# Maxima of two heads from two partition halves, with 64-row matmuls, in an attention and expert kernel on eight cores

## What was changed

The latent is kept twice, in rows 0 to 63 of `latS` and in rows 64 to 127 of `latR`, each with the row of ones and zeros in its other half. Queries of even rounds stay in rows 0 to 63 of `q_sb`, those of odd rounds go to rows 64 to 127. A max pass step now handles half of the queries of a pair of rounds: two matmuls of 64 rows, one from each partition half, follow each other into the two banks of one `pw`, and VectorE takes the two maxima in one instruction. The max pass leads by four rounds in place of three. Maxima of a pair are reduced, transposed, copied and moved together at even steps. Scores of odd rounds use `latR`.

```diff
-LEAD = 3
+LEAD = 4
@@ def q_step(m):
-    return -2 if m == 1 else 2 * m - 5
+    return -3 if m == 1 else 2 * m - 5
@@ def second_job(s):
-    if -3 <= s <= -1:
-        return ("a", s + 4)
+    if -4 <= s <= -2:
+        return ("a", s + 5)
@@ TensorE, max pass
-                        j, kh, hb = kp // 4, kp // 2 % 2, kp % 2
-                        k0 = kh * 1024 + hb * 512
+                        ra, j, kc = r2 // 2 * 2, r2 % 2 * 2 + kp // 8, kp // 2 % 4
                         n = SLOT[("max", s, kp // 2)]
-                        if hb == 0:
+                        if kp % 2 == 0:
                             free_slot(n)
-                        mm = t.matmul(pw[n % 2][:, hb * 512:(hb + 1) * 512], q_sb[:, r2 % 8, j * 128:(j + 1) * 128],
-                                      latZ[batch(r2)][:, k0:k0 + 512], start=True, stop=True)
-                        if hb == 1:
-                            mm.then_inc(s_p1, 1)
+                            t.matmul(pw[n % 2][:, 0:512], q_sb[0:64, ra % 8, j * 128:(j + 1) * 128],
+                                     latS[batch(r2)][0:64, kc * 512:(kc + 1) * 512], start=True, stop=True)
+                            t.matmul(pw[n % 2][:, 512:1024], q_sb[64:128, (ra + 1) % 8, j * 128:(j + 1) * 128],
+                                     latR[batch(r2)][64:128, kc * 512:(kc + 1) * 512], start=True,
+                                     stop=True).then_inc(s_p1, 1)
@@ TensorE, turning the maxima
-                        if s >= -2 and s + 2 < NR:
-                            t.wait_ge(s_neg, s + 3)
-                            t.transpose(psb[6 + (s + 1) % 2][:, 0:128], neg_sb[:, s % 2, :],
-                                        id_sb[:, :]).then_inc(s_tt, 1)
+                        if s % 2 == 0 and -2 <= s < NR - 2:
+                            t.wait_ge(s_neg, (s + 2) // 2 + 1)
+                            for h in range(2):
+                                mm = t.transpose(psb[6 + (s + 1) % 2][:, h * 128:(h + 1) * 128], neg_sb[:, h, :],
+                                                 id_sb[:, :])
+                            mm.then_inc(s_tt, 1)
@@ TensorE, scores
-                        t.matmul(ps[n % 2], latS[batch(s)][:, kp * 128:(kp + 1) * 128], q_sb[:, s % 8, :], start=True,
+                        lat = latS[batch(s)] if s % 2 == 0 else latR[batch(s)]
+                        t.matmul(ps[n % 2], lat[:, kp * 128:(kp + 1) * 128], q_sb[:, s % 8, :], start=True,
                                  stop=True).then_inc(s_s, 1)
@@ VectorE, maxima
-                        v.reduce_max(mx_sb[:, r2 % 2, j // 2, j % 2:j % 2 + 1], pw[n % 2],
-                                     axis=AX.X).then_inc(s_p1v, 1)
+                        v.reduce_max(mx_sb[:, r2 // 2 % 2, :, r2 % 2 * 2 + j // 4, j % 4],
+                                     pw[n % 2].rearrange("p (h k) -> p h k", h=2), axis=AX.X).then_inc(s_p1v, 1)
...
-                if r2 < NR:
+                if r2 < NR and r2 % 2 == 1:
                     v.wait_ge(s_p1v, DVE_AT[SLOT[("max", s, 7)]])
-                    v.reduce_max(neg_sb[:, r2 % 2, 0:4], mx_sb[:, r2 % 2, :, :], axis=AX.X,
+                    v.reduce_max(neg_sb[:, :, 0:4], mx_sb[:, r2 // 2 % 2, :, :, :], axis=AX.X,
                                  negate=True).then_inc(s_neg, 1)
@@ VectorE, queries of odd rounds
-                    v.tensor_copy(q_sb[0:64, (2 * i + 1) % 8, :], bank[64:128, 0:512]).then_inc(s_p1v, 1)
+                    v.tensor_copy(q_sb[64:128, (2 * i + 1) % 8, :], bank[64:128, 0:512]).then_inc(s_p1v, 1)
@@ SyncE, moving the maxima
-                if s + 2 < NR:
-                    y.wait_ge(s_tc, s + 3)
-                    for j in range(4):
-                        y.dma_start(out=q_sb[64:65, (s + 2) % 8, j * 128:(j + 1) * 128],
-                                    in_=tT_sb[j:j + 1, s % 2, :]).then_inc(s_mr[s % 2], 16)
+                if s % 2 == 0 and -2 <= s < NR - 2:
+                    y.wait_ge(s_tc, (s + 2) // 2 + 1)
+                    for h in range(2):
+                        row = 64 if h == 0 else 0
+                        for j in range(4):
+                            y.dma_start(out=q_sb[row:row + 1, (s + 2 + h) % 8, j * 128:(j + 1) * 128],
+                                        in_=tT_sb[j:j + 1, h, :]).then_inc(s_mr[h], 16)
```

More of the change, by code:

```diff
@@ L228, in build @@
     latS = [at(f"latS{b}", [128, T], BF16, (R4, R5 + 8 * KB)[b]) for b in range(NB)]
-    latZ = [at(f"latZ{b}", [128, T], BF16, (R4, R5 + 8 * KB)[b] + 4 * KB) for b in range(NB)]
+    latR = [at(f"latR{b}", [128, T], BF16, (R4, R5 + 8 * KB)[b] + 4 * KB) for b in range(NB)]
     lv_sb = [at(f"lv{b}", [128, 16, 192], BF16, (R4, R5 + 8 * KB)[b] + 8 * KB) for b in range(NB)]
@@ L278, in build @@
     sm_sb = keep("sm", [128, 2, 16], F32, 128)
-    mx_sb = keep("mx", [128, 2, 4, 2], F32, 64)
+    mx_sb = keep("mx", [128, 2, 2, 4, 4], F32, 256)
     neg_sb = keep("neg", [128, 2, 128], BF16, 512)
@@ L418, in side_job @@
                     if i < 4:
-                        emptied(SLOT[("x", i - 4, 2)])
+                        emptied(SLOT[("x", i - 5, 2)])
                     if i == 16:
@@ L489, in pv @@
                         t.wait_ge(s_nrm, g - 1)
-                    t.wait_ge(s_tc, min(g + 2, NR))
+                    t.wait_ge(s_tc, min((g + 1) // 2 + 1, NR // 2))
                     t.wait_ge(s_zd, tiles_upto(g - 1))
@@ L661, in vector_prog @@
                 v.memset(latS[b][64:65, :], 1.0).then_inc(s_init, 1)
-                v.memset(latZ[b][64:128, :], 0.0).then_inc(s_init, 1)
+                own(v.memset(latR[b][0:64, :], 0.0))
+                v.memset(latR[b][0:1, :], 1.0).then_inc(s_init, 1)
                 v.memset(lv_sb[b][:, :, 0:64], 1.0).then_inc(s_init, 1)
@@ L679, in vector_prog @@
             v.wait_ge(s_pja, 5)
-            v.tensor_copy(latZ[0][0:64, :], latS[0][0:64, :]).then_inc(s_lz, 1)
+            v.tensor_copy(latR[0][64:128, :], latS[0][0:64, :]).then_inc(s_lz, 1)
             v.wait_ge(s_pj, 7)
-            v.tensor_copy(q_sb[0:64, 1, :], ps[4][64:128, :]).then_inc(s_pjv, 1)
+            v.tensor_copy(q_sb[64:128, 1, :], ps[4][64:128, :]).then_inc(s_pjv, 1)
             for i in range(2, 4):
@@ L874, in vector_prog @@
                         side = 6 + (s + 1) % 2
[L875 to L879, removed]
+                        if s % 2 == 0 and -2 <= s < NR - 2:
+                            m = (s + 2) // 2
+                            v.wait_ge(s_tt, m + 1)
+                            for h in range(2):
+                                v.wait_ge(s_mr[h], m * 64)
+                            v.tensor_copy(tT_sb[0:4, :, :].rearrange("p h q -> p (h q)"),
+                                          psb[side][0:4, 0:256]).then_inc(s_tc, 1)
                         if first_job(s) is not None and first_job(s)[0] == "z":
@@ L895, in vector_prog @@
                     v.wait_ge(s_p1a, ACT_AT[SLOT[("x", 21, 2)]])
-                    v.tensor_copy(latZ[1][0:64, :], latS[1][0:64, :]).then_inc(s_lz, 1)
+                    v.tensor_copy(latR[1][64:128, :], latS[1][0:64, :]).then_inc(s_lz, 1)
                 if s == DIG0 - 2:
@@ L1202, in gpsimd_prog @@
             load_wq(3)
-            g.memset(q_sb[64:128, :, :], 0.0).then_inc(s_qz, 1)
+            for r in range(8):
+                z = g.memset(q_sb[64:128, r, :] if r % 2 == 0 else q_sb[0:64, r, :], 0.0)
+            z.then_inc(s_qz, 1)
             g.dma_start(out=wv_sb[:, :, :], in_=wvp_d[:, :, :]).then_inc(s_wv, 16)
-            g.wait_ge(s_p1, SLOT[("x", -1, 2)] + 1)
+            g.wait_ge(s_p1, SLOT[("x", -2, 2)] + 1)
             for p in range(4):
```

## The computation

```python
def attn(x):                                   # x: 16 x 2048 x 1024, 8 heads of 256
    q = (x @ Wq.T).reshape(b, t, 8, 256)
    lat = x @ Wkv_down.T                       # 64 wide
    k = (lat @ Wk_up.T).reshape(b, t, 8, 256)
    v = (lat @ Wv_up.T).reshape(b, t, 8, 256)
    s = einsum('bqhd,bkhd->bhqk', q, k) * 256 ** -0.5
    return einsum('bhqk,bkhd->bqhd', softmax(s), v) @ Wo.T

def ffn(x):                                    # 8 experts, each takes the best 512 tokens
    p = softmax(x @ gate_w.T)
    g, m = top_k(p.transpose(0, 2, 1), 512)
    h = gelu(x[m] @ w1) @ w2                   # 1024 -> 4096 -> 1024
    return zeros.at[m].add(g * h)

x = layernorm(x + attn(x)); x = layernorm(x + ffn(x))
```

## The kernel as it stood

| what | value |
|---|---|
| time, median of 3 runs | 3032.54 us |
| lowest and highest of them | 2831.76 and 3161.93 us |
| the profiled execution: its own time | 2834.07 us |
| its span (slowest core; all cores 2821.8 to 2832.4) | 2832.4 us |
| TensorE busy | 2679.5 us, 95% |
| VectorE busy | 1089.4 us, 38% |
| ScalarE busy | 1087.9 us, 38% |
| mean granted clock of TensorE, core 0 | 0.994 |

### One profiled run, no edit

How to read it: one execution, slowest core, us unless ns; L and a number is a source line. 1 busy time by engine, 2 the same in 40 slices (tenths; PEclk the granted TensorE clock), 3 DMA queues, 4 the chain that set the end, 5 groups by cost and what they waited for, 6 DMA issues and landing times.

```text
span 2832.4 us, 40960 instructions; the slowest of 8 cores (2821.8 to 2832.4 us)
## 1 busy us (share of the span) xinstructions
PE 2679.5 (95%) x13070; PEld 1213.8 (43%) x13328; DVE 1089.4 (38%) x1657; ACT 1087.9 (38%) x1923; POOL 408.1 (14%) x353
## 2 busy tenths in 40 slices
PE   4899999999899799999999999999999999999998
PEld 2343344333333344444444444444444444444443
DVE  4888878888999634111010110100101101101225
ACT  0678777887777740211201202112012021121126
POOL 2000000100100221120120210101101102011451
PEclk8999999999999999999999999999999999999999
DMA  8432112232321555882774676478269179278658
GB/s 134 61 58 56 46 41 54 61 72 60 72 53 49 121 122 93 141 122 49 127 123 71 105 118 105 78 118 131 50 118 160 26 139 135 44 133 125 175 162 284
DMA packets 153542, 282.73 MB, mean 100 GB/s; under 512 B 15232, under 2 KB 80896, under 8 KB 153344
## 3 DMA queue, kind: packets, MB, share of 16 engines
q0 software_dynamic: 126432, 212.86, 46.0%
q1 hardware_dynamic: 24608, 58.85, 6.1%
q10 hardware_dynamic: 2304, 8.39, 0.8%
HBM read 356.52 MB, written 75.50 MB: 153 GB/s over the span
## 4 chain that ended last, share of the span: by engine, by line
PE 83%; ACT 5%; DVE 4%; issue 4%; DMA 2%; POOL 0%; SPq 0%; DVEq 0%; ACTq 0%; another core or an unknown queue 0%; POOLq 0%
PE ps L612 31%; PE ps L640 31%; PE ps L552 6%; PE ps L525 5%; PE ps L496 5%; ACT E L1132 4%; DVE mx L869 2%; PE ps L357 2%; DMA xTs<-xT 1%; PE ps L565 1%; PE ps L409 1%; PE ps L408 1%; DMA ffna<-zt 1%; DVE zt L699 1%; ACT rS L1062 1%
## 5 line engine op out<-in xcount | busy, mean ns | idle before, releaser
L640 PE MATMUL ps<-w2h,hT 128*128 128x512 bf16 x4003 | 891.3, 379 | 4.9
L612 PE MATMUL ps<-xinT,w1p 128*128 128x512 bf16 x4011 | 883.2, 379 | 8.8 <-DVE xinT L912 2.6
L1146 ACT ACTIVATE hT<-ps 128x512 bf16<-128x512 f32 x512 | 305.4, 597 | 1446.5 <-PE ps L612 1424.5
L1132 ACT ACTIVATE E<-ps 128x512 bf16<-128x512 f32 x1024 | 594.0, 594 | 132.0 <-PE ps L552 90.5
L869 DVE TENSOR_REDUCE mx<-ps 128x1 f32<-128x1024 f32 x512 | 618.9, 1222 | 64.2 <-PE ps L525 49.1
L612 PEld LDWEIGHTS ps<-xinT,w1p 128*128 128x128 bf16 x4096 | 398.6, 98 | 482.2 <-issue 4.7
L640 PEld LDWEIGHTS ps<-w2h,hT 128*128 128x128 bf16 x4096 | 397.6, 98 | 467.8
L1025 DVE TENSOR_SCALAR y<-ps,g 128x512 f32<-128x512 f32 x120 | 90.1, 751 | 1023.0 <-PE ps L640 1022.9
L525 PE MATMUL ps<-latZ,qs 128*128 128x512 bf16 x994 | 374.5, 380 | 42.7 <-DVE zt L701 20.1
L552 PE MATMUL ps<-qs,latS 128*128 128x512 bf16 x1004 | 380.5, 379 | 26.2 <-ACT E L1132 22.5
L496 PE MATMUL ps<-E,lv 128*128 128x512 bf16 x1003 | 380.2, 379 | 12.4 <-ACT E L1132 5.1
(11 more groups left out here) (190 smaller groups left out, 1087.3 us busy)
## 6 DMA issues: line engine op xcount, KB each, us to landing
w2h<-w POOLq DMA_DIRECT2D x15, 4096.0 KB, 37.6
w1p<-w POOLq DMA_DIRECT2D x29, 2048.0 KB, 15.0
xt<-x SPq DMA_DIRECT2D x32, 512.0 KB, 3.8
ffna<-zt SPq DMA_DIRECT2D x30, 512.0 KB, 4.2
l<-ffna SPq DMA_DIRECT2D x24, 512.0 KB, 8.2
xTs<-xT POOLq DMA_DIRECT2D x16, 512.0 KB, 20.5
out<-l ACTq DMA_DIRECT2D x16, 512.0 KB, 13.3
xg<-zt POOLq DMA_DIRECT2D x30, 256.0 KB, 3.0
```

The lines of the kernel that those rows point to most:

```text
L612: mm = t.matmul(ps[n % 3], w1_sb[j // 8][:, k, (j % 8) * 128:(j % 8 + 1) * 128], xinT_sb[:, k, :], start=(k == 0), stop=(k == 7))
L640: mm = t.matmul(ps[3 + n % 2], hT_sb[:, fc, sp * 128:(sp + 1) * 128], w2_sb[dc][:, fc, :], start=(fc == 0), stop=(fc == 31))
L1132: c.activation(out=E_sb[:, n % 8, :], in_=ps[n % 2], func=AF.Exp, scale=1.0 / 16.0).then_inc(s_exp, 1)
L1146: c.activation(out=hT_sb[:, j, :], in_=ps[n % 3], func=AF.Gelu).then_inc(s_ge, 1)
```

## Timing with the edit

Faster: a run takes 0.63% less time than it did.

| | before | changed |
|---|---|---|
| time, median of 5 runs | 2834.68 us | 2816.10 us |
| spans of the cores, profiled execution | 2821.8 to 2832.4 us, median 2827.1 | 2807.8 to 2813.4 us, median 2810.9 |
| mean granted clock, core medians | 0.995 to 0.996 | 0.989 |

The ratio is 0.9937, 95% interval 0.9923 to 0.9951: 0.6% faster, about 18 us.

What follows compares the result with a forecast made beforehand. The prediction saw TensorE, VectorE and ScalarE close together in the attention loop, with VectorE's 12.5 us a step limiting the gain. It summed 2834 - 40 + 5 to about 2800 us, range 2740 to 2905.

Steps and rivals of the forecast that it cites:

- a gain of 40 us in the loop: Attention loop: of the TensorE time saved, a real gain of 0.6 to 0.7 us a step, about 40 us.
- 5 given back: Ahead of the first scores: one more round of maxima, 9.8 us, costs some 5 us after the shorter tail.
- eight matmuls a step hidden beside another: Attention loop, TensorE: second of each two maximum matmuls removed if array halves run at once, 1.7 us a step, 109 over 64 rounds.
- VectorE's 12.5 us stay: Attention loop: VectorE stays busy about 12.5 us a step, 9.8 in eight maxima, so little of TensorE's saving reaches the end.
- The way to the other side: Attention loop: sixteen shape changes cost TensorE 2.7 us a step against 1.7 saved; about 2900 us; slower by over 2%: 0.33.

## Looking back

### Why the forecast held in range and not in reason

The forecast was 2800 us, 34 below before, from a gain of 40 us in the loop and 5 given back; measured were about 18. The direction and the range held, with a good part of luck: the range took in everything from 94 us faster to 71 slower, and the gain came mainly from an edit that the forecast didn't consider. Its parts:

- **The cause of the gain was wrong.** The forecast took it from the array: eight matmuls a step hidden beside another, 8 x 0.21 = 1.7 us of TensorE, of which a third would show. The trace shows that they are hidden (both start at 605.66 us) and that TensorE has almost nothing of it. The step from a 128-row matmul to the 64-row pair takes 0.312 us and the step back 0.319, against 0.216 among equals, and the next spacing is 0.010 longer than usual, so 0.209 of each 0.216 us is given back. Measured over two key tiles without a wait, 1.290 us against 1.293 with 128-row matmuls, it is 0.003 us a pair, 1.5 us over 512 pairs where the forecast had 109 to draw on. With the same kernel on 128-row matmuls the loop was only 7.0 us longer (889.5 against 882.5); the other 5.5 us of these aren't explained.
- **The main cause of the outcome is the placing.** With the two 128-row maximum matmuls of before merely issued one behind the other, at the even key tile, the kernel took 0.9941 of its time, and the loop lost 13.7 of the 27.1 us. That the whole change comes to the same time (0.9937) is because its other parts take 13.4 us more out of the loop and put 12.9 ahead of it. With the placing alone VectorE's idle time ahead of its maxima fell from 18.7 to 6.2 us in 350, since a maximum can begin 0.43 us earlier; at the same time the scores come closer together, and ScalarE's busy time for the 1024 exponentials fell from 594.0 to 561.0 us. How the 13.7 us divide between these two isn't shown. The forecast did not see that line of the change at all: it counted matmuls and not when the second half of a double bank becomes complete.
- **The loop's 27.1 us** add up from single edits: placing 13.7, 64 rows 7.0, lead about 3.5 (raised alone), and 2.9 left for turning and moving maxima by pairs, which was not run alone. The forecast's 40 us, 0.6 to 0.7 a step, measured 27.1, 0.4 a step.
- **What was given back was too small.** The forecast had 5 us net for the extra round. With the lead of four rounds alone, start and loop moved by +11.7 and -3.5, so 8 us, and the core spans by 7; the change's start moved by 12.9. Of this start, 3.4 us (97.5 against 94.1) come with the 64-row matmuls: the granted clock from 45 to 95 us on core 2 was 0.61, against 0.90 with 128 rows. Full speed is 2.4 GHz, so that much of this stretch ran at the lower level, 1.2 GHz. From 150 to 900 us it was 1.00 in both.
- **"VectorE's 12.5 us stay" was not the limit it was taken for.** With maxima of half size VectorE had 78 us idle ahead of them in 350 and the changed loop gained 7.8 us, 0.12 a step. (The working is also a little off: 45.7 us of 54 are 12.1 us of a step for VectorE, and 43.6 are 11.5 for ScalarE, where it has 12.5 and 11.7. Nothing hangs on it.) Steps with an output tile stayed at 14.1 us and steps with new queries at 13.1 (core 2). TensorE's stream, about 12.1 us, and its waits for exponentials (25 us in 750) and for the output tile's evacuation (14.5 us in 750) make up most of a step; which of these would give way was not tried.
- **The way to the other side was half there.** The forecast's rival had each of sixteen changes of shape at up to 0.17 us, 2.7 us a step against 1.7 saved. Measured are 0.096 us going in and 0.103 coming out, with 0.010 behind it, so 1.67 against 1.73. With the two 64-row matmuls set apart, so that the changes double and nothing overlaps, the loop grew by 142 us. The Trainium skill, "TensorEngine Tiling (Array Packing)", section "Tiling Modes", says that changing the tiling mode drains the engine; the trace agrees that a change costs, 0.10 us each way, and doesn't show whether the engine drains. The page gives no price. The Trainium skill, "TensorE: Matmul & The Clock Gate", section "Why this matters for your kernels", says that matmuls in distinct row groups run at once, with starts at most 4 ns apart; the trace agrees, with a median of 4 ns over 399 pairs.

Left open, beside what is said above: whether the 0.10 us is the pipeline running empty or the weight load (0.09 to 0.10 us) that is no longer early. The trace shows both at the same place, and no run parted them.

### What to carry to other kernels

When a consumer waits for two halves of a buffer, issue both halves next to each other; here this alone, with nothing removed, was worth as much as a rewrite of the maxima over partition halves. A single pair of half-height matmuls side by side hardly pays: between full-height ones of 512 columns it saved 0.216 us and cost 0.209. Several pairs in a row would, by an estimate from the same numbers, save 0.216 us each and pay the 0.209 once; no run tried it. Price each edit of a bundle by itself, since the round of extra lead took back 7 us that a kernel with the placing alone does not pay.

### What the runs showed of the hardware

- A change between 128-row and 64-row matmuls costs 0.096 us going in and 0.103 coming out (medians, full clock), and the spacing behind the next matmul is 0.226 us in place of 0.216. A lone 64-row matmul between 128-row ones costs the same 0.63 us as a pair.
- Two exponentials whose inputs are both ready take 1.08 us together (128x512, recorded as one row of two), 0.54 each, where a single one is 0.59; in the changed kernel, and in the one with the placing alone, this makes the union of their busy time 560.8 and 561.0 us for 1024, against 594.0 before.
- Halving a maximum from 1024 to 512 columns took it from 1.22 to 0.69 us.
- The granted clock ahead of the loop depended on the shape of the matmuls: from 45 to 95 us on core 2 it was 0.61 with 64-row pairs and 0.64 with 64-row matmuls set apart, against 0.89 and 0.90 with 128 rows at the same lead, though in each case VectorE paced them and TensorE was busy 29 to 31 us of the 50.
